# Attention of a gated block: PV_LAG, the distance in head slots from a head's scores to its product with V, goes from 6 to 5

## The diff under test

One constant. Everything that hangs on it moves by one slot: the product with V of head h stands in slot h + 5 in place of h + 6, and the groups are closed by VectorE in slots 9, 13, 1 and 5 in place of 10, 14, 2 and 6 (the last two of the next batch). The low part of an odd head's turned probabilities stays in an even slot (3 after its scores).

```diff
-    SPLIT_LAG, TURN_LAG, TR_LAG, PV_LAG = 1, 2, 3, 6
+    SPLIT_LAG, TURN_LAG, TR_LAG, PV_LAG = 1, 2, 3, 5
     GROUP_LAG = PV_LAG + JH
     RES_LOAD, X_LOAD, C_LOAD, ROWS_LOAD = 2, 3, 14, 14
     K_STACK, Q_STACK = (5, 6, 7, 8), (9, 10, 11, 12)
     K_SLOTS, K_EVAC = (0, 1, 2, 3), (2, 4)
     X_SLOTS, X_EVAC = (0, 2), (1, 3)
     Q_SLOTS, Q_EVAC = (4, 5, 6, 7), (6, 8)
     V_SLOTS, V_EVAC, V_SPLIT = ((8, 9), (10, 11)), (10, 12), (11, 13)
     Y_SLOTS, Y_EVAC = (8, 10), (9, 11)
     O_SLOTS, O_EVAC = ((12, 13), (14, 15)), (14, 15)
     LN_SLOT, C_SLOT, XN_SLOT = 7, 12, 10
```

## The computation

```python
def xattn(x, context, Wq, Wk, Wv, Wo, bo):     # 16 heads of 32
    q, k, v = x @ Wq.T, context @ Wk.T, context @ Wv.T      # split into heads
    scores = einsum('bhqd,bhkd->bhqk', q, k) * SCALE         # causal mask
    probs = softmax(scores)
    y = einsum('bhqk,bhkd->bhqd', probs, v)
    return y @ Wo.T + bo
x = x + tanh(g_xattn) * xattn(layernorm(x), ctx, ...)
x = x + tanh(g_ffn) * (top-6 of 8 experts + shared MLP)(layernorm(x))
```

## Where the time went without the edit

| what | us |
|---|---|
| time, median of 3 runs | 1902.89 (1900.71 to 1904.76) |
| profiled execution, its own time | 1910.31 |
| its span | 1908.6 |
| PE busy | 1842.6 (97%) |
| DVE busy | 1452.8 (76%) |
| ACT busy | 960.2 (50%) |
| POOL busy | 811.3 (43%) |
| 300 to 340 us (attention): PE / DVE / ACT / POOL busy | 39.24 / 32.88 / 31.33 / 20.33 |
| 560 to 680 us (end of attention): PE busy of 120 | 100.48, granted clock 0.84 |

### Its profile

The page is one execution under the profiler, slowest core; times in us unless marked ns, Lnnn a source line. Parts: engine busy times, 40 slices in busy tenths (PEclk is TensorE's granted clock), DMA queues, the critical chain, the costliest instruction groups (busy, mean ns, idle before and its releaser), DMA issues.

```text
span 1908.6 us, 32817 instructions
## 1 busy us (share of the span) xinstructions
PE 1842.6 (97%) x11280; PEld 1556.7 (82%) x11280; DVE 1452.8 (76%) x3217; ACT 960.2 (50%) x2260; POOL 811.3 (43%) x1067
## 2 busy tenths in 40 slices
PE   6999999999997899999999999999999999999999
PEld 5889988998896778888878888877888887888887
DVE  5788888888775777777887777787777778867776
ACT  4777877787776643334443433353434334433332
POOL 3445555555445443424624343353333443333330
PEclk9999999999997899999999999999999999999999
DMA  7888898998886332121132212114122112311111
GB/s 219 172 189 191 190 197 191 201 207 190 193 197 160 84 112 84 45 78 45 55 115 73 66 56 76 46 40 149 47 75 78 47 54 71 118 44 67 45 45 45
DMA packets 217029, 207.96 MB, mean 109 GB/s; under 512 B 113824, under 2 KB 169120, under 8 KB 216864
## 3 DMA queue, kind: packets, MB, share of 16 engines
q1 hardware_dynamic: 216864, 205.86, 42.3%
HBM read 111.43 MB, written 18.87 MB: 68 GB/s over the span
## 4 chain that ended last, share of the span: by engine, by line
PE 74%; DVE 13%; issue 5%; POOL 3%; ACT 2%; DMA 1%; SPq 1%; DVEq 0%; POOLq 0%; ACTq 0%
PE gate_up L1297 31%; PE down L1811 18%; PE bank L797 16%; PE scores L900 2%; DVE ops_lo L1154 2%; DVE acc L1662 2%; PE probs_t L931 2%; POOL hidden L1510 1%; PE rows_t L787 1%; DVE x_in L651 1%; DVE probs L729 1%; PE y L924 1%; PE down L1790 1%; PE y L922 1%; ACT probs L607 1%
## 5 line engine op out<-in xcount | busy, mean ns | idle before, releaser
L1297 PE MATMUL gate_up<-xo_hi,ops_hi 128*128 128x512 f32 x1120 | 440.5, 393 | 13.4 <-DVE hidden L1273 4.5
L1297 PE MATMUL gate_up<-xo_hi,ops_lo 128*128 128x512 f32 x1120 | 436.6, 390 | 0.0
L1297 PE MATMUL gate_up<-xo_lo,ops_hi 128*128 128x512 f32 x1120 | 436.4, 390 | 0.0
L607 ACT ACTIVATE probs<-probs,neg_max 128x128 f32<-128x128 f32 (+1 forms) x512 | 229.3, 450 | 108.2 <-DVE neg_max L729 106.5
L1662 DVE SCALAR_TENSOR_TENSOR acc<-down,scale,acc 128x512 f32<-128x512 f32 x320 | 239.0, 748 | 35.1 <-PE down L1811 34.7
L1297 PEld LDWEIGHTS gate_up<-xo_hi,ops_hi 128*128 128x128 f32 x1120 | 210.6, 188 | 67.5 <-DVE gated L1273 9.6
L1811 PE MATMUL down<-d_hi,h_hi 128*128 128x512 f32 x640 | 249.0, 389 | 0.0
L1811 PE MATMUL down<-d_lo,h_hi 128*128 128x512 f32 x640 | 249.0, 389 | 0.0
L1811 PE MATMUL down<-d_hi,h_lo 128*128 128x512 f32 x640 | 249.0, 389 | 0.0
L1297 PEld LDWEIGHTS gate_up<-xo_lo,ops_hi 128*128 128x128 f32 x1120 | 210.5, 188 | 44.4
L1297 PEld LDWEIGHTS gate_up<-xo_hi,ops_lo 128*128 128x128 f32 x1120 | 210.6, 188 | 42.3
(11 more groups left out here) (183 smaller groups left out, 4423.3 us busy)
## 6 DMA issues: line engine op xcount, KB each, us to landing
g_raw<-in_w_gate SPq DMA_DIRECT2D x40, 512.0 KB, 3.8
u_raw<-in_w_up SPq DMA_DIRECT2D x40, 512.0 KB, 3.8
d_raw<-in_w_down SPq DMA_DIRECT2D x40, 512.0 KB, 3.7
k_stack<-k_hi SPq DMA_DIRECT2D x128, 128.0 KB, 2.5
q_stack<-q_hi SPq DMA_DIRECT2D x128, 128.0 KB, 2.5
c_in<-in_ctx_t SPq DMA_DIRECT2D x16, 512.0 KB, 4.4
x_in<-in_x SPq DMA_DIRECT2D x16, 512.0 KB, 5.3
k_stack<-k_lo SPq DMA_DIRECT2D x64, 128.0 KB, 2.6
```

Source lines behind the costliest of these rows:

```text
L607: ins = act.activation(p, p, ACT.Exp, bias=neg_max[:, s, t:t + 1], scale=-1.0, accum_out=row_sum[:, s, t:t + 1])
L1297: ins = pe.matmul(gu_ps[bank][:], ops[x][:, which, a, c, :], xo[y][:, b, c, :], start=(begins and c == 0 and i == 0), stop=(c == CH - 1 an ...
```

## Forecast, written ahead of the run

TensorE was taken to be busy nearly without a break in attention, waiting on VectorE's low part of the y rows. Winning back 0.6 of 0.8 us per batch, 9 us over 15 batches, gave 1894 us, range 1889 to 1902.

## On the chip

New time over old: 0.9975, so close to no change.

Measured beside the kernel before: 1896.69 us median (1895.03 to 1899.20, 11 runs) against 1902.03 (1897.86 to 1905.28, 11 runs), ratio 0.9975 with a 95% interval of 0.9965 to 0.9985: faster by 0.25%. The change's time hardly moved between the two, the time of the kernel before did.

A forecast was written before the change was run, and what follows sets the result against it.

The forecast's parts named there:

- its one sizeable steady wait: Attention's output projection on TensorE waits for VectorE's low part of the y rows: 8.6 us in 13 waits over 410 us.
- 0.6 us per batch: Expected part of the output projection's 0.8 us wait per batch won back by moving the group's closing to slot 9.
- idle time taken up: VectorE's idle time ahead of slot 10, 0.44 us, the only part won by moving the 1.1 us closing alone.
- a lighter slot 6: The earlier group's closing leaves slot 6 for slot 5, so VectorE comes into slot 9 less late; no separate size.
- the sum: Gain in attention: 0.6 us of the 0.8 us wait per batch, over 15 batches 9 us.
- 9 us of gain: Whole gain expected in attention, 0.6 us per batch over 15 batches; faster by over 0.2% given 0.74.
- The earlier product stalls TensorE nowhere: Product with V wants turned probabilities 2.3 us sooner; DMA issued about 5 us ahead lands in 3.1, so no stall.
- The way to the other side: Landings up to 6.1 us make TensorE wait about 1 us per batch, 16 us against 9: 1910 us; slower 0.08.

## Looking back

### Why the prediction was right, and which of its terms was wrong

The main cause of the measured outcome is a collision of VectorE and GpSimd that the new order of VectorE's work avoids. In the kernel before, in slot 10 of every steady batch, VectorE's second layernorm scaling ran beside GpSimd's subtraction for head 10 and took 1271 ns, where with nothing of GpSimd beside it it takes 532. VectorE was the engine that TensorE's output projection then waited for, 0.72 us in each batch. With GpSimd's subtraction merely held back until the scalings were done, and nothing else changed, the kernel took 1898.04 us against 1906.48, ratio 0.9946; with the closings alone moved one slot earlier, which parts the two as well, it took 1896.95 against 1909.64, ratio 0.9934; the change beside the first of these took 1897.35, ratio 0.9943.

Point by point:

- *TensorE bounds attention, and its one sizeable steady wait is for VectorE's low part of the y rows.* Right. The wait, 8.6 us from 150 to 560 us (11 times 0.72 and two shorter ones elsewhere in the batch), is gone after the change, and the 12 steady batches got 10.2 us shorter in the traces.
- *Moving the closing out of slot 10 shortens VectorE's chain and ends that wait; 0.6 us per batch, from idle time taken up and a lighter slot 6.* Right in effect and direction, wrong in what the gain is made of. The 1.73 us of the layernorm scalings was read as their cost. It was 1.0 us of work and 0.73 us of being held up beside GpSimd, and this collision is no term of the sum. The low part that TensorE awaits came 0.89 us sooner (4.76 us after slot 10's scores in place of 5.65), and that is made of three terms: the order of VectorE's work won some 0.9 us, a new collision took 0.7 back, since the closing's last step is held up in slot 9 (1.16 for 0.42 us, in 12 of 13 batches), and the collision that went gave 0.73. With the collision alone gone and the closing left in slot 10, the waits of this stretch fell from 8.6 to 0.3 us. That the closing's move would have ended them with the scalings' collision left in place is not shown; with its own collision in slot 9 it brought the scalings forward by only 0.16 us against a wait of 0.72. VectorE did come into slot 9 less late, as forecast: its maxima began 0.69 us after that slot's scores in place of 0.99.
- *9 us of gain.* The forecast of 1894 us (1889 to 1902) held the measured 1896.69. That 0.6 us per batch came near the measured 0.85 is luck, since two collisions that the sum did not hold, one lost and one won, nearly cancel. The comparison that the forecast was made for gave 5.3 us, a later one 9.1 (medians). What the prediction took for a constant of the kernel, the wait per batch, hangs on which of two engines is held up. With only the product moved earlier, and the same program order on VectorE, VectorE was held up in 2 batches of 13 in place of 13, and the kernel took 1903.15 us. The kernel before ran at medians of 1902, 1906 and 1910 us in three series while the change stood at 1897 in both of its own. A race that falls out differently from execution to execution would explain this, but it is not shown: both traces of the kernel before are of executions at 1909 to 1910 us.
- *The earlier product stalls TensorE nowhere, since the DMA is issued about 5 us ahead and lands in 3.1, and the odd heads' low part is done in time.* This step failed. It was read off the steady batches, where it nearly holds: 2.1 us of waits in 410, with head 10's DMA issued 3.9 us ahead of its product (324.71 and 328.63) in the batch shown. In the first batch and at the end of attention it doesn't; over the whole stage the product's waits for probabilities turned by DMA went from 8.4 us in 4 to 21.1 us in 9, and those for the odd heads' low part from none to 3.0 us in 3. The longest, 7.25 us, shows a chain of three engines. GpSimd stood 13 us waiting for a load of the expert stage, so that the subtraction behind it in program order, and the transposing DMA behind that, came late (GpSimd, SyncE, TensorE after the change):

```profile
580.14 2.34 POOL L1234 TENSOR_TENSOR t_sum<-x_t 128x1024 f32<-128x1024 f32 x1 [12.97 <-DMA x_t<-x_hat_t]
582.43 1.78 POOL L493 TENSOR_TENSOR halves<-probs,halves 128x384 f16<-128x384 f32 x2
```

```profile
583.37 1.24 SPq L394 DMA_TRANSPOSE turned<-halves  x1
```

```profile
586.34 0.21 PE L922 MATMUL y<-v_parts,turned 128*128 128x64 bf16 x1 [7.25 <-DMA turned<-halves]
```

- Waits of other kinds went away: for maxima 6.1 to 0.8 us, for the odd heads' transposes 3.9 us to none. All these kinds together went from 18.4 to 24.9 us, but the last two batches of attention still took 81.1 us in place of 83.1. With the collision kept away in both, the kernel with the earlier product took 1900.17 us and the one without 1898.04. So the product five slots behind, for which the change is named, gains nothing that can be measured once the collision is gone. By itself it gained 6.5 us (1903.15 against 1909.64), and there VectorE was held up in 11 batches of 13 fewer. The traces' time stamps show how narrow this is: in the 26 batches in which GpSimd started 521 ns or less after the first scaling VectorE was held up each time, and in the 13 in which it started after 525 to 535 ns only once. GpSimd starts 0.07 to 0.08 us after ScalarE's cast of the same head ends, and that cast ended 442 to 444 ns after the first scaling began in the first trace of the kernel before, 443 to 457 ns with the product moved earlier. Why it did is open. The closings that the change moves along take GpSimd to 1.5 us after the scalings begin, far from that edge.
- *The way to the other side, late landings at about 1 us once per batch.* Landings reached 7.5 us, but the waits were 3 in 11 steady batches, none over 0.8 us.

The Trainium skill, page SBUF — State Buffer, section Who interferes with whom, states that VectorE in a 2-port mode, which tensor_scalar can enter, and GpSimd take turns on a shared pair of ports, and that the one that issues second is fully blocked. The traces agree that one of the two is held up and never both: the second scaling took 1271 ns in place of 532, or else GpSimd's subtraction 1.25 us in place of 0.92. Which of them issued first the bars don't tell: the second scaling's bar begins 0.06 to 0.08 us ahead of GpSimd's in both outcomes. The same section says that a VectorE instruction with two SBUF inputs contends with a GpSimd instruction that reads SBUF; by that rule the closing's multiplication would be held up by the subtraction for head 8, and it is, 1.16 for 0.42 us.

### What to carry to other kernels

Before pricing an instruction from a row, compare the fastest and slowest of its kind: a spread like 545 to 1271 ns for one shape was here a wait inside the instruction's own bar, which the list of waits did not show. Look then at what GpSimd ran in that moment. When VectorE and GpSimd collide on the critical chain, a wait on the engine with slack can get the time back, as the one on GpSimd did here (1898.04 us for 1906.48), or an order of work that moves their starts apart. Count the start of each step from the engine that bounds the stage: that shows how much a moved instruction wins and how much it only moves. And when one constant moves several things, vary them one at a time before crediting the one that it is named for.

### What the runs showed of the hardware

A collision of the two engines can fall either way from one batch to the next at nearly the same spacing: with GpSimd's start 0.52 us after the scalings', VectorE lost 0.73 us in one batch and GpSimd 0.33 us in another. In the time stamps of three traces VectorE lost all 26 times in which the spacing was 521 ns or less, and once in the 13 in which it was 525 to 535 ns.

The collisions elsewhere cost TensorE no wait that shows: the change raised the mean of the closing's multiplication from 585 to 1080 ns, 37.5 to 69.1 us in all, and VectorE's busy time from 1452.8 to 1467.8 us, in a kernel that became faster. Head 8's subtraction is only a part of that. In each steady batch another closing's multiplication takes 1.9 us, beside GpSimd's low part of the context (1.89 us at 217.17, GpSimd's 2.38 us from 216.39). TensorE had no wait for VectorE from 150 to 560 us all the same, though the one in slot 9 lies ahead of the low part that TensorE awaits.
